# Graph kernel: the first pass's tile multiplications moved half a turn later inside the build loop, and a looser wait for DVE's high one-hots

**Profile.** How to read it: one execution, slowest core, us unless ns; L and a number is a source line. 1 busy time by engine, 2 the same in 40 slices (tenths; PEclk the granted TensorE clock), 3 DMA queues, 4 the chain that set the end, 5 groups by cost and what they waited for, 6 DMA issues and landing times.

```text
span 8136.4 us, 148381 instructions
## 1 busy us (share of the span) xinstructions
PE 6060.6 (74%) x35873; PEld 4480.1 (55%) x35874; DVE 4638.1 (57%) x12397; ACT 2224.3 (27%) x5372; POOL 1870.5 (23%) x2227
## 2 busy tenths in 40 slices
PE   5466677667986899979999776666666736777775
PEld 4211244445976797858878565555454634444444
DVE  8799866665122213151111659899898565666666
ACT  0266534332000101020000134444442212333333
POOL 0200000000000000000000145665661006777750
PEclk9855588887988898979999989999998877777778
DMA  1144455554968694515555177887882004444431
GB/s 58 39 132 132 141 159 161 162 162 130 343 274 337 281 362 172 202 69 201 202 178 202 67 244 259 264 263 258 266 259 87 0 12 115 126 127 124 127 93 56
DMA packets 676052, 1392.61 MB, mean 171 GB/s; under 512 B 142095, under 2 KB 523721, under 8 KB 624454
## 3 DMA queue, kind: packets, MB, share of 16 engines
q1 hardware_dynamic: 559472, 1051.42, 37.2%
q0 software_dynamic: 107904, 330.32, 13.3%
q10 hardware_dynamic: 8446, 8.48, 0.4%
HBM read 1188.49 MB, written 202.18 MB: 171 GB/s over the span
## 4 chain that ended last, share of the span: by engine, by line
PE 39%; DVE 19%; DMA 15%; issue 15%; POOL 5%; DVEq 4%; ACT 2%; SPq 1%; ACTq 0%; POOLq 0%
PE bank L1169 19%; PE bank L1274 5%; DMA ACC<-counts_d 4%; PE bank L2135 4%; DMA ACC<-joins_d 3%; PE bank L839 3%; DMA arena<-joins_d 3%; POOL X L1452 3%; DMA X<-kv_table,arena 2%; DVE ACC L2282 2%; PE bank L856 1%; POOL arena L1452 1%; DVE arena L949 1%; DVE arena L939 1%; PE bank L1255 1%
## 5 line engine op out<-in xcount | busy, mean ns | idle before, releaser
L1169 PE MATMUL bank<-arena 128*128 128x384 bf16 (+2 forms) x9016 | 1214.7, 295 | 110.8 <-DVE arena L1140 81.2
L1169 PEld LDWEIGHTS bank<-arena 128*128 128x128 f16 x9016 | 1060.9, 146 | 251.8 <-DVE arena L1140 82.7
L1220 DVE TENSOR_REDUCE node_max<-bank 128x128 f32<-128x384 f32 (+2 forms) x343 | 142.3, 415 | 1741.0 <-PE bank L1174 1741.0
L918 ACT CAST arena<-bank 128x392 f16<-128x392 f32 x1568 | 754.6, 486 | 794.4 <-PE bank L857 648.9
L2074 POOL DMA_INDIRECT arena<-xp_table,arena x832 | 844.3, 1015 | 264.7 <-issue 256.2
L1169 PE MATMUL bank<-arena,ACC 128*128 128x96 bf16 (+2 forms) x8134 | 774.4, 257 | 115.0 <-DVE arena L1140 60.7
L856 PE MATMUL bank<-arena 128*128 128x392 f16 x1568 | 683.0, 441 | 215.1 <-DVE arena L939 120.5
L839 PE MATMUL bank<-X,ACC 128*128 128x384 bf16 x2401 | 623.8, 379 | 293.7 <-DMA ACC<-counts_d 293.7
L1298 ACT ACTIVATE arena<-bank 128x256 f32<-128x256 f32 (+3 forms) x600 | 202.4, 338 | 2322.1 <-PE bank L1255 2113.7
L2135 PE MATMUL bank<-arena 128*128 128x258 f32 x1664 | 668.3, 535 | 225.8 <-DVE ACC L2282 189.0
L1169 PEld LDWEIGHTS bank<-arena,ACC 128*128 128x128 f16 x8134 | 718.3, 150 | 167.3 <-DVE arena L1140 61.4
(11 more groups left out here) (436 smaller groups left out, 9926.8 us busy)
## 6 DMA issues: line engine op xcount, KB each, us to landing
ACC<-counts_d SPq DMA_DIRECT2D x215, 1568.0 KB, 7.3
arena<-counts_d SPq DMA_DIRECT2D x184, 1568.0 KB, 6.1
counts_d<-arena SPq DMA_DIRECT2D x1568, 98.0 KB, 1.7
arena<-seqb_d SPq DMA_DIRECT2D x105, 512.0 KB, 5.9
dlast<-q_table SPq DMA_DIRECT2D x278, 128.0 KB
X<-q_table SPq DMA_DIRECT2D x278, 128.0 KB
norm_work<-q_table SPq DMA_DIRECT2D x138, 128.0 KB
ACC<-q_table SPq DMA_DIRECT2D x138, 128.0 KB
```

Of the source, the lines that this page charges most:

```text
L918: act.copy(staged_c[:, j % NSLOT, :], bank[j % 4][:, 0:EXT]).then_inc(counts_staged, 1)
L1169: m = pe.matmul(got[:, 0:3 * w], weights[:, s, :], hsplit[:, s * 3 * w:(s + 1) * 3 * w], start=(s == 0), stop=(extra_rows and s == TILES - 1))
```

**Starting point.**

- time, median of 3: 8135.41 us (8131.38 to 8136.8)
- profiled execution, own time: 8138.19 us
- its span: 8136.4 us
- mean granted TensorE clock: 0.844 of full speed
- PE busy: 6060.6 us (74%)
- PE weight loads: 4480.1 us (55%, beside PE)
- DVE busy: 4638.1 us (57%)
- ACT busy: 2224.3 us (27%)
- POOL busy: 1870.5 us (23%)
- DMA: 171 GB/s over the span
- L856 (counts of a slot), first and last start: 371.1 and 1924.3 us
- L839 (tile multiplication), first start: 995.0 us

**Task.**

```python
h = h @ W
msg = h[src] * norm[:, None]
out = jax.ops.segment_sum(msg, dst, num_segments=n_nodes)
return out + b
```

**Patch.** PE no longer takes the tile's 49 matmuls in slots 0 to 15 of one turn. It takes the first 25 in slots 8 to 15 (three each, four in the last) and the other 24 in slots 0 to 7 of the next turn; 24 left over follow the loop. DVE's reduction and addition of a finished tile move from slots 4 and 6 to slots 10 and 12. From turn 50 on, DVE's high one-hot for slot j + 8 waits for the product of slot j - 8, which read the buffer that it overwrites, where it waited for the product of slot j. The low one-hots, built once in 8 slots, move behind the addition to `current` and keep their wait. SP's side is as it was.

```diff
+        MID = TILES - 3 * HALF
...
                     m.then_inc(product_done, 1)
-                    if tile is not None:
-                        if j == 0:
+                    if tile is not None and j < HALF and tile > 0:
+                        for s in range(MID + 3 * j, MID + 3 * j + 3):
+                            tile0_matmul(pe, (tile - 1) % 2, s)
+                    if tile is not None and j >= HALF:
+                        if j == HALF:
                             pe.wait_ge(b_in[tile % 2], i * 16 + 16 * (tile // 2 + 1))
                             if tile > 0:
                                 pe.wait_ge(acc_added, i * 2 + tile)
-                        for s in range(3 * j, 3 * j + 3 if j < U - 1 else TILES):
+                        for s in range(3 * (j - HALF), 3 * (j - HALF) + 3 if j < U - 1 else MID):
                             tile0_matmul(pe, tile % 2, s)
...
                 for b in range(2):
                     turn_(i, FIRST + 2 + b, b, 1 + b)
+            for s in range(MID, TILES):
+                tile0_matmul(pe, (GTURNS - FIRST - 2) % 2, s)
             for tile in range(GTURNS - FIRST - 1, TILES):
                 whole_tile(tile)
...
                 for j in range(U):
-                    v.wait_ge(product_done, i * (step * U) + (n * U + j + 1))
+                    v.wait_ge(product_done, i * (step * U) + (n * U + j + 1 - (HALF if n >= FIRST else 0)))
                     ahead = n * U + j + HALF
                     v.tensor_scalar(hi_now[:, (j + HALF) % U, 0:HW_], iota_hi[:, 0:HW_], hi_tab[:, ds(i * (step * U) + ahead, 1)],
                                     None, ALU.is_equal).then_inc(pair_built, 1)
-                    if j % HALF == HALF - 1:
-                        h = j // HALF
-                        v.tensor_tensor(lo_now[:, h * HALF:(h + 1) * HALF, :], iota_lo.unsqueeze(1).to_broadcast([P, HALF, P]),
-                                        lo_tab[:, ds(i * (step * U) + (n * U + (h + 2) * HALF), HALF)].unsqueeze(2)
-                                        .to_broadcast([P, HALF, P]), ALU.is_equal).then_inc(lo_built, 1)
                     v.wait_ge(counts_staged, i * (step * U) + (n * U + 4 + j + 1))
                     v.wait_ge(slot_out[j], i * (step * 16) + (n * 16 + 16))
                     v.wait_ge(current_set, i * (step * U) + (n * U + NSLOT + j))
                     v.tensor_tensor(current[:, j * EXT:(j + 1) * EXT], staged_c[:, j % NSLOT, :],
                                     current[:, ds(prev[j] * EXT, EXT)], ALU.add).then_inc(current_set, 1)
-                    if tile is not None and j == 4:
+                    if j % HALF == HALF - 1:
+                        h = j // HALF
+                        v.wait_ge(product_done, i * (step * U) + (n * U + j + 1))
+                        v.tensor_tensor(lo_now[:, h * HALF:(h + 1) * HALF, :], iota_lo.unsqueeze(1).to_broadcast([P, HALF, P]),
+                                        lo_tab[:, ds(i * (step * U) + (n * U + (h + 2) * HALF), HALF)].unsqueeze(2)
+                                        .to_broadcast([P, HALF, P]), ALU.is_equal).then_inc(lo_built, 1)
+                    if tile is not None and j == 10:
                         m = summed(i, step, tile)
-                    if tile is not None and j == 6:
+                    if tile is not None and j == 12:
                         st.reached(m)
                         added(i, step, tile)
```

**Effect.** New time over old: 0.9621, so faster.

The changed kernel takes 7828.47 us (median of 4, 7816.74 to 7834.66) beside 8136.1 us for the kernel before (median of 4); the ratio is 0.9621, 95% interval 0.9605 to 0.9638. It is faster by 308 us.

The account below looks back on a forecast made before the run. DVE was taken as the next limit, at 13.4 us a turn instead of 20 us. 46 turns x 6.6 us save about 300 us, less 10 us for loop ends and DMA queue: 7845 us, 8 in 10 between 7795 and 7905.

Parts of the forecast that it names:

- PE's stand behind the load and the slow clock after it: In turns with tiles: PE idles 5.8 us waiting for the load, and four slow slots then cost another 2.4 us.
- The wait for the load goes away: From slot 9 to the next turn's slot 8, some 14 slots give 11 us; the load needs 7.5 us.
- DVE sets the new turn, 13.4 us: DVE's 12.5 us of work at 0.91 busy gives 13.7 us a turn, 13.4 us with a looser wait; PE alone 11.5.
- The sum: Whole stage with tiles: 46 turns x 6.6 us, about 300 us saved, of which 10 us kept back.
- DVE's looser wait shortens the turn a little: In turns with tiles, one looser wait of DVE brings its limit from 13.7 to 13.4 us.
- DMA still fits: DMA's 10.4 us a turn is 0.78 of the new turn, so it should fit, though stores queue behind a load.
- PE stuck at the lower clock: Rival: PE never regains the full clock, sixteen slots take 21.3 us, kernel 8195 us; no own chance, any slowdown 0.03.

**Why the prediction was right, and where it was right by luck.**

The forecast was 7845 us in a range of 7795 to 7905 us, 0.95 for faster. The kernel took 7828.47 us where it took 8136.1 us before: direction and size are right. A turn below is the 16 slots from one tile load's issue to the next; the stage has 46 of them.

**The gain is PE's stand behind the load and the slow clock after it: right.** A turn went from 19.96 to 13.65 us, 6.3 us. Of these 4.6 us are PE's idle time in front of the tile (5.97 to 1.36 us a turn), and the rest is PE's slots, of which fewer run at the lower of the two clock levels after the wait (granted clock 0.85 to 0.96; of a tile's 49 matmuls 11.2 ran slow, now 2.6). With PE's half turn alone, DVE's waits as before, the kernel took 7844.7 us; this is the main cause. The page "TensorE: Matmul & The Clock Gate" of the Trainium skill, section "What's actually happening", says that the throttled clock is the default and activity releases it. The trace agrees: before the change every stand (5.4 to 6.5 us) was followed by slow slots, after it 16 of 28 stands of over 1 us were, and where PE hardly stood at all (0.02 us a turn, without the register reads) the granted clock was 1.00.

**The wait for the load goes away: wrong.** The prediction gave the load 14 slots, 11 us, counting from slot 9, where SP's program issues it. But SP and PE aren't in the same slot. Already before the change the load went out when PE was in slot 14, at 1206.66, 1.5 us before PE's turn was over; the prediction read that row and still counted from slot 9. From there to slot 8 PE has some 10 slots of 0.72 us, 7.2 us, about what the load needs (7.4 us). The change then moved SP further behind: it issued its store 9 some 3 us after DVE's addition 9 had started, where it was 0.6 us, and the load 1.2 us later, in 28 of 43 turns when PE was in slot 0 to 2 of the next turn and in the others in slot 13 or 14. From the next turn's slot 1 to slot 8 PE needs 5 to 6 us, so a wait is left in most turns, 1.36 us on average. That the tile before doesn't hold the load back was right: SP's pauses of every kind are 0.12 us a turn.

**DVE sets the new turn, 13.4 us: wrong limiter, close number.** The turn is 13.65 us, but DVE stands still for 1.8 us of it. With DVE's register read left out, which took 0.7 us of standing a turn off DVE ahead of its first one-hot, the kernel took 7836.98 us and the turn stayed at 13.73 us. What sets it is a chain of SP and the load: the load is issued; 4.1 to 4.9 us later SP starts its own read of 16 row numbers and is held there until 6.64 us behind the issue; the first store follows at 7.25 us, the tenth 9 x 0.575 us later at 12.43 us; 1.22 us of waits and the next issue make 13.65 us. Adding 1.26 us of work ahead of the held read cost only 0.32 us a turn (7844.79 us), because the read's end is tied to the load. Leaving SP's read out (the counts then go to other rows) gave no shorter mean turn: the load held DVE's read instead, in each second turn (15.6 and 11.8 us, 7823.08 us). Leaving both out gave 11.70 us a turn and 7743.06 us. So the step that failed is the one that took DVE's share of busy time, 0.91, for the next limit and didn't ask for SP, whose work no share of busy time shows. The sum came out right by luck. 13.4 us was too high for DVE: with both reads left out its work filled 11.5 us a turn, and with the 0.7 us at its read that is about 12.2 us, an estimate from these two traces. It happened to lie 0.25 us from SP's chain.

**DVE's looser wait shortens the turn a little: not shown beside PE's part.** Undoing it leaves the turn at 13.72 us, 3 us in all. On the kernel before, alone, it took 8 us out of the changed stage and the kernel took 8116.32 us, ratio 0.9968 (0.9958 to 0.9977); part of that difference has no place in the trace.

**DMA still fits: right.** Forecast 0.78 of the turn, measured 0.76; at 11.70 us a turn it was 0.92, and the load still took 7.4 us.

**PE stuck at the lower clock: didn't come.** Granted 0.96. With the last gaps gone it was 1.00.

**What to carry to other kernels.**

When several engines run their own loops, a transfer's slack is counted from where the issuing queue stands in time, not from the slot number in which its program issues it: read both times from one timeline. Before a gain is limited by "the next busiest engine", add up the queue that only issues transfers, its instructions one after the other with its register reads, since no busy share holds it. A register read from on-chip memory that falls into a large load can wait for that load, and taking it off one engine can move the hold to the next: look for one on every engine. Leaving the reads out gave 85 us here; moving them ahead of the load's issue, which could keep the results right, wasn't tried.

**What the runs showed of the hardware.**

A read of 16 registers from SBUF took 1.05 us on SP and 1.19 us on DVE in the turns without tile loads. In the turns with them it depended on when it started. On DVE, started under 2.5 us behind the issue of a 1568 KB load, it took 1.1 us in most cases (up to 1.7 us). Started 3.5 to 5.1 us behind the issue it took 1.5 to 3.2 us and ended 6.3 to 7.0 us behind it, on SP and on DVE alike (medians 6.6 to 6.7 us), 0.7 to 0.9 us before the load landed. Started 5.2 to 6.0 us behind it, it took 1.1 to 1.8 us and ended 6.86 us behind it (median). The Trainium skill, "DMA: Bandwidth & Descriptors", section "Latency and other measured facts", gives about 600 ns as the floor of `tensor_load`, which is the instruction of this read; the shortest here took 1.04 us. Why the read is held, and only in that part of the load, no run here shows.

Two instructions of DVE in a row overlap: the high one-hot (0.34 us) and the addition (0.36 us) follow each other at 0.52 us a pair. So the same work counts for less busy time when it is packed: DVE was busy 12.4 us a turn in the kernel before, and 11.5 us in the one without register reads. A busy time read at a slow pace overstates what the engine needs at a fast one.
